# Mamba block with a routed MLP on one core: preparation steps moved between VectorE, ScalarE and GpSimd, and the convolution's taps in reverse order

### What is the reference?

```python
h = layernorm(x) * (1 + ca) + sa
z, xbc, dt = split(h @ W_in)                      # 4096 | 4096 + 2*128 | 64
xbc = silu(causal_conv1d(xbc, conv_w, conv_b))    # 4 taps
x, B, C = split(xbc)                              # 64 heads x 64 | 128 | 128
dt = softplus(dt + dt_bias)
dA_cs = cumsum(dt * A)                            # inside chunks of 128 tokens
L = exp(tril(dA_cs[i] - dA_cs[j]))
y = (C @ B.T * L) @ (dt * x) + exp(dA_cs) * (C @ state) + D * x
state = exp(dA_cs[last]) * state + B.T @ (exp(dA_cs[last] - dA_cs) * dt * x)
x = x + ga * (rmsnorm(y * silu(z)) @ W_out)
```

### What does the change do?

The reading of h out of PSUM (h0, h1), the softplus' u, the copies cs and lg0, the casts hi, mid, pa0, pa1 and the copies t0, t1 go from DVE to ACT; the high part of h is made a second time from PSUM rather than from h. The normalisation xh0 to xh3 goes from DVE to POOL. Steps get new slots (h0 and its high part in one, pt0, pt1, ct and bt later, mid, pa1 and pa2 later), `normed` goes from u = 8, 9, 11, 14 to 6, 8, 18, 22, and the residual and its store come later. The convolution takes its taps with shifts 3, 2, 1 rather than 1, 2, 3, and the addition of `edge_w` stands behind the first tap.

```diff
@@ PE (and what its reads of the bank wait for, likewise)
-                now = {8: "ht0", 9: "ht1", 10: "dt", 12: "b", 13: "c", 17: "gram", 18: "cs", 20: "last", 21: "pt0", 22: "pt1",
-                       24: "ct", 25: "bt"}
+                now = {8: "ht0", 9: "ht1", 10: "dt", 12: "b", 13: "c", 17: "gram", 18: "cs", 20: "last", 22: "pt0", 24: "pt1",
+                       25: "ct", 26: "bt"}
@@ ACT
+                if name in ("h0", "h1", "hh0", "hh1"):
+                    k = int(name[-1])
+                    act.wait_ge(*pe_pro(sc, f"ht{k}"))
...
+                    dst = h32[:, k, :] if len(name) == 2 else h_hi[:, sc % 2, k, :]
+                    inc(act.activation(dst, bs[:, :], ACT.Identity, bias=sa_t[:, k, b:b + 1], scale=ca_t[:, k, b:b + 1]))
+                elif name == "u":
+                    act.wait_ge(*act_pro(sc, "ex"))
+                    inc(act.activation(dt_u[:, :], dt_e[:, :], ACT.Identity, bias=ones[:, 0:1]))
+                elif name == "cs":
+                    act.wait_ge(*pe_pro(sc, "cs"))
+                    inc(act.activation(cs[:, :], bs[:, 0:CH * HEADS], ACT.Copy))
+                elif name == "hi":
+                    act.wait_ge(*act_pro(sc, "cs"))
+                    inc(act.activation(cs_hi[:, :], cs[:, :], ACT.Copy))
+                elif name == "pa0":
+                    act.wait_ge(*act_pro(sc, "hi"))
+                    inc(act.activation(part(0), by_group(cs_hi[:, :]), ACT.Copy))
+                elif name == "mid":
+                    act.wait_ge(*dve_pro(sc, "r"))
+                    inc(act.activation(cs_mid[:, :], cs_r[:, :], ACT.Copy))
+                elif name == "pa1":
+                    act.wait_ge(*act_pro(sc, "mid"))
+                    inc(act.activation(part(1), by_group(cs_mid[:, :]), ACT.Copy))
+                elif name == "lg0":
+                    act.wait_ge(*pe_pro(sc, "last"))
+                    inc(act.activation(logs[:, 0, :], bs[:, 0:CH * HEADS], ACT.Copy))
+                elif name in ("t0", "t1"):
...
+                    inc(act.activation(parts_t[0:NGRP // 2 * GP, half, :], bs[0:NGRP // 2 * GP, :], ACT.Copy))
...
-                now = {9: ["hh0"], 10: ["hh1"], 12: ["ex", "rawb", "tb"], 13: ["rawc", "tc"], 21: ["decays"], 24: ["ecs"], 25: ["bt"]}
+                now = {8: ["h0", "hh0"], 9: ["h1", "hh1"], 12: ["ex", "u", "rawb", "tb"], 13: ["rawc", "tc"], 18: ["cs", "hi", "pa0"],
+                       20: ["lg0", "mid", "pa1"], 21: ["decays"], 22: ["t0"], 24: ["t1"], 25: ["ecs"], 26: ["bt"]}
@@ DVE, convolution
                 if tap == 0:
                     v.wait_ge(a_tap, GT * k + i + 1)
-                    if sc % 2 == 1:
-                        if i == 0:
-                            v.wait_ge(p_edge, k - NGRP * (sc + 1) // 2 + 1)
-                        v.tensor_tensor(at[:, 0:HALO], at[:, 0:HALO], edge_w[:, GT * g + i, :], ALU.add).then_inc(d_edge, 1)
-                        v.wait_ge(d_edge, (k - NGRP * (sc + 1) // 2) * GT + i + 1)
                 else:
                     v.wait_ge(d_cv, HALO * (GT * k + i) + tap)
-                shift = tap + 1
+                    if tap == 1 and sc % 2 == 1:
+                        v.wait_ge(d_edge, (k - NGRP * (sc + 1) // 2) * GT + i + 1)
+                shift = HALO - tap
                 v.scalar_tensor_tensor(out=at[:, shift:SUP], ...).then_inc(d_cv, 1)
+                if tap == 0 and sc % 2 == 1:
+                    if i == 0:
+                        v.wait_ge(p_edge, k - NGRP * (sc + 1) // 2 + 1)
+                    v.tensor_tensor(at[:, 0:HALO], at[:, 0:HALO], edge_w[:, GT * g + i, :], ALU.add).then_inc(d_edge, 1)
@@ DVE, slots
-                now = {0: ("st0", "st1"), 1: ("st2", "st3"), 2: ("ag0", "ve"), 5: ("xh0", "xh1"), 6: ("xh2", "xh3"),
-                       8: ("h0", "h0"), 9: ("h1", "h1"), 10: ("raw", "abs"), 11: ("edge", "edge"), 12: ("u", "zz"),
-                       13: ("b0", "b2"), 14: ("den", "rec"), 15: ("c0", "c2"), 17: ("gram", "floor"), 18: ("cs", "pa0"),
-                       19: ("r", "pa2"), 20: ("lg0", "lg1"), 21: ("t0", "t0"), 22: ("t1", "t1")}
+                now = {0: ("st0", "st1"), 1: ("st2", "st3"), 2: ("ag0", "ve"), 10: ("raw", "raw"), 11: ("abs", "edge"), 12: ("zz", "zz"),
+                       13: ("b0", "b2"), 14: ("den", "rec"), 15: ("c0", "c2"), 17: ("gram", "floor"), 19: ("r", "r"), 20: ("lg1", "lg1"),
+                       21: ("pa2", "pa2")}
...
-                if u in (8, 9, 11, 14) and sc > 0:
-                    normed(sc - 1, (8, 9, 11, 14).index(u))
+                if u in (6, 8, 18, 22) and sc > 0:
+                    normed(sc - 1, (6, 8, 18, 22).index(u))
@@ POOL
+                elif name in ("xh0", "xh1", "xh2", "xh3"):
+                    c = int(name[2])
+                    pool.wait_ge(*pool_pro(sc, "rstd"))
+                    pool.tensor_scalar(x_ln[:, c, :], x_ln[:, c, :], mv[:, c, 0:1], rstd[:, c:c + 1], ALU.subtract,
+                                       ALU.mult).then_inc(p_pro, 1)
...
-                if u == 18 and sc > 0:
+                if u == 24 and sc > 0:
                     residual(sc - 1)
-                now = {9: ["hl0"], 10: ["hl1"], 16: ["l0", "l1", "l2"]}
+                now = {5: ["xh0", "xh1"], 6: ["xh2", "xh3"], 9: ["hl0"], 10: ["hl1"], 16: ["l0", "l1", "l2"]}
```

More of the change, by code:

```diff
@@ L49 @@
 PE_STEPS = ["ht0", "ht1", "dt", "b", "c", "gram", "cs", "last", "pt0", "pt1", "ct", "bt"]
[L50 to L54, removed]
+DVE_STEPS = ["st0", "st1", "st2", "st3", "ag0", "ag1", "ag2", "ag3", "ve", "raw", "abs", "edge", "zz", "b0", "b1", "b2",
+             "den", "rec", "c0", "c1", "c2", "gram", "dt", "da", "floor", "r", "lg1", "pa2"]
+ACT_STEPS = ["h0", "hh0", "h1", "hh1", "ex", "u", "rawb", "tb", "rawc", "tc", "sb", "sc", "ln", "cs", "hi", "pa0", "lg0", "mid", "pa1",
+             "decays", "t0", "t1", "ecs", "bt"]
+POOL_STEPS = ["rstd", "xh0", "xh1", "xh2", "xh3", "hl0", "hl1", "l0", "l1", "l2"]
 def adaln_mamba_moe(nc, x, w_in, conv_w, conv_b, a_row, d_col, dt_bias, norm_w, w_out, gate_t, wgu, wd, c_t, wmod,
@@ L231, in pool_pro @@
             return p_pro, sc * len(POOL_STEPS) + POOL_STEPS.index(name) + 1
+        by_group = lambda ap: ap.rearrange("p (q h) -> p q h", h=GH)
+        part = lambda a: parts[:, :, :, a, :].rearrange("p c g h -> p (c g) h")
         def heads_bc(table, c, g):
@@ L344, in store_parts @@
                 for half in range(2):
-                    sp.wait_ge(*dve_pro(sc, f"t{half}"))
+                    sp.wait_ge(*act_pro(sc, f"t{half}"))
                     sp.dma_start(parts_d[sc, half * (NGRP // 2) * GP:(half + 1) * (NGRP // 2) * GP, :],
@@ L388, in _ @@
                         load_res(sc - 1)
-                    if u == 20 and sc >= 1:
+                    if u == 25 and sc >= 1:
                         store_mid(sc - 1)
-                    if u == 24 and sc + 1 < NSUP:
+                    if u == 25 and sc + 1 < NSUP:
                         store_parts(sc + 1)
-                    if u == 26 and sc + 1 < NSUP:
+                    if u == 27 and sc + 1 < NSUP:
                         store_ecs(sc + 1)
@@ L400, in _ @@
             sp.wait_ge(p_lz, NIT)
-            sp.wait_ge(*dve_pro(NSUP - 1, "t1"))
+            sp.wait_ge(*act_pro(NSUP - 1, "t1"))
             sp.wait_ge(st_parts, 32 * NSUP)
@@ L498, in taken @@
                 sc, u = divmod(n, CH * NGRP)
-                use = {8: (dve_pro, "h0"), 9: (dve_pro, "h1"), 10: (dve_pro, "raw"), 12: (act_pro, "rawb"), 13: (act_pro, "rawc"),
-                       17: (dve_pro, "gram"), 18: (dve_pro, "cs"), 20: (dve_pro, "lg1"), 21: (dve_pro, "t0"), 22: (dve_pro, "t1"),
-                       24: (act_pro, "ecs"), 25: (act_pro, "bt")}
+                use = {8: (act_pro, "hh0"), 9: (act_pro, "hh1"), 10: (dve_pro, "raw"), 12: (act_pro, "rawb"), 13: (act_pro, "rawc"),
+                       17: (dve_pro, "gram"), 18: (act_pro, "cs"), 20: (dve_pro, "lg1"), 22: (act_pro, "t0"), 24: (act_pro, "t1"),
+                       25: (act_pro, "ecs"), 26: (act_pro, "bt")}
                 if u == 5 and sc > 0:
@@ L623, in h_turn @@
                 def h_turn(k):
-                    pe.wait_ge(*dve_pro(sc, "xh3"))
+                    pe.wait_ge(*pool_pro(sc, "xh3"))
                     for c in range(CH):
@@ L636, in pro @@
                 elif name == "dt":
-                    pe.wait_ge(*dve_pro(sc, "h1"))
+                    pe.wait_ge(*act_pro(sc, "h1"))
                     if sc == 0:
@@ L654, in pro @@
                 elif name == "last":
-                    pe.wait_ge(*dve_pro(sc, "cs"))
+                    pe.wait_ge(*act_pro(sc, "cs"))
                     mm = pe.matmul(bs[:, 0:CH * HEADS], ident_sb[:, P - 1:P].to_broadcast([P, P]), cs[:, :], start=True, stop=True)
@@ L693, in gate_rows @@
                 mm.then_inc(mod_mm, 1)
-            before = {"ht1": (dve_pro, "h0"), "dt": (dve_pro, "h1"), "b": (dve_pro, "raw"), "c": (act_pro, "rawb"),
```

(45 more changed lines are left out.)

### What did one profiled run look like?

The page is one execution under the profiler, slowest core; times in us unless marked ns, Lnnn a source line. Parts: engine busy times, 40 slices in busy tenths (PEclk is TensorE's granted clock), DMA queues, the critical chain, the costliest instruction groups (busy, mean ns, idle before and its releaser), DMA issues.

```text
span 3444.0 us, 61332 instructions
## 1 busy us (share of the span) xinstructions
PE 3176.3 (92%) x21120; PEld 2616.9 (76%) x21120; DVE 2456.6 (71%) x5217; ACT 1787.2 (52%) x3068; POOL 1846.5 (54%) x1788
## 2 busy tenths in 40 slices
PE   5989998999999899999989989999589999999999
PEld 3666776776777677677767767777489999999999
DVE  5767787888778878778877877787466555555554
ACT  2555665666665566665556656656333333333332
POOL 1666665566665566666556766666653333233233
PEclk7999999999999999999999999999799999999999
DMA  2222222322222222222223223222300000000000
GB/s 80 83 70 84 86 67 69 92 75 76 71 86 80 69 76 82 69 75 83 78 72 89 66 57 86 82 82 69 142 8 7 14 8 14 8 14 7 8 14 7
DMA packets 204374, 206.99 MB, mean 60 GB/s; under 512 B 21760, under 2 KB 160704, under 8 KB 203296
## 3 DMA queue, kind: packets, MB, share of 16 engines
q1 hardware_dynamic: 204064, 202.95, 20.2%
HBM read 187.69 MB, written 15.20 MB: 59 GB/s over the span
## 4 chain that ended last, share of the span: by engine, by line
PE 66%; DVE 21%; issue 6%; ACT 3%; POOL 3%; SPq 0%; DMA 0%; DVEq 0%; ACTq 0%; POOLq 0%
PE bank L608 7%; PE bank L450 7%; PE bank L770 6%; PE bank L771 6%; PE bank L772 6%; PE bank L452 6%; PE bank L451 6%; PE bank L571 5%; DVE x_t L1293 5%; PE bank L591 4%; PE bank L552 3%; PE bank L522 3%; PE bank L536 2%; DVE x_t L1288 1%; DVE x_t L1273 1%
## 5 line engine op out<-in xcount | busy, mean ns | idle before, releaser
L1667 POOL TENSOR_TENSOR z_t<-z_t,x_t 128x512 f32<-128x512 f32 x256 | 331.8, 1296 | 610.0 <-DVE x_t L1273 610.0
L1778 POOL TENSOR_TENSOR hid_lo<-hid,hid_hi 128x256 fp32r<-128x256 f32 x384 | 284.1, 740 | 638.9 <-ACT hid_hi L1031 638.8
L1293 DVE SCALAR_TENSOR_TENSOR x_t<-bank,cw,x_t 128x511 f32<-128x511 f32 (+2 forms) x768 | 573.2, 746 | 59.2 <-ACT x_t L895 43.8
L608 PE MATMUL bank<-wout,z_t 128*128 128x256 f32 x2048 | 492.0, 384 | 2.8 <-POOL z_t L1667 2.8
L608 PEld LDWEIGHTS bank<-wout,z_t 128*128 128x128 f32 x2048 | 389.2, 193 | 93.2 <-issue 33.8
L1041 ACT ACTIVATE hid<-bank 128x256 f32<-128x256 f32 x384 | 147.1, 383 | 596.4 <-PE bank L772 596.2
L770 PE MATMUL bank<-h_hi,wgu_hi 128*128 128x256 f32 x1536 | 442.9, 288 | 9.8 <-issue 9.8
L771 PE MATMUL bank<-h_lo,wgu_hi 128*128 128x256 f32 x1536 | 436.9, 284 | 0.0
L772 PE MATMUL bank<-h_hi,wgu_lo 128*128 128x256 f32 x1536 | 435.4, 283 | 0.0
L911 ACT ACTIVATE bank<-bank 128x512 f32<-128x512 f32 x512 | 280.1, 580 | 278.0 <-PE bank L536 276.5
L1511 DVE TENSOR_TENSOR hid<-hid,bank 128x256 f32<-128x256 f32 x384 | 161.6, 421 | 357.0 <-PE bank L772 307.1
(11 more groups left out here) (212 smaller groups left out, 7749.0 us busy)
## 6 DMA issues: line engine op xcount, KB each, us to landing
grow<-exp_cs SPq DMA_DIRECT2D x448, 128.0 KB, 3.6
wx_raw<-in_w_in SPq DMA_DIRECT2D x64, 512.0 KB, 4.3
wz_raw<-in_w_in SPq DMA_DIRECT2D x64, 512.0 KB, 4.1
wout<-w_out_norm SPq DMA_DIRECT2D x56, 512.0 KB, 3.4
wgu_raw<-in_wgu SPq DMA_DIRECT2D x4, 1536.0 KB, 14.7
x_ln<-in_x SPq DMA_DIRECT2D x8, 512.0 KB, 4.7
wout<-in_w_out SPq DMA_DIRECT2D x8, 512.0 KB, 3.7
rows_m<-cs_parts SPq DMA_DIRECT2D x256, 6.0 KB
```

Source lines behind the costliest of these rows:

```text
L608: mm = pe.matmul(bacc[c // 2][:, (c % 2) * DM:(c % 2 + 1) * DM], z_t[:, k % 2, i, c * P:(c + 1) * P], wout[:, k % 2, i, :], start=(g == 0 ...
L1293: v.scalar_tensor_tensor(out=at[:, shift:SUP], in0=bp[:, 0:SUP - shift], scalar=cw[:, GT * g + i, HALO - shift:HALO - shift + 1], in1=at[: ...
L1667: pool.tensor_tensor(z_t[:, k % 2, :, at], z_t[:, k % 2, :, at], x_t[:, k % 2, :, at], ALU.mult).then_inc(p_gate, 1)
L1778: pool.tensor_tensor(hid_lo[:, m % HIDS, :], hid[:, m % 3, :], hid_hi[:, m % HIDS, :].bitcast(F32), ALU.subtract).then_inc(ff_lo, 1)
```

### What were the times without the change?

| | |
|---|---|
| time, median of 3 runs (range) | 3444.44 us (3437.45 to 3446.56) |
| the profiled execution: its own time, its span | 3445.87 us, 3444.0 us |
| busy: PE, PEld, DVE, ACT, POOL | 92%, 76%, 71%, 52%, 54% |
| chain that ended last: PE, DVE, issue, ACT, POOL | 66%, 21%, 6%, 3%, 3% |
| granted TensorE clock, mean | 0.971 |

### Faster or slower?

Run time went down by 1.6%.

3389.77 us (median of 4 runs, 3389.14 to 3390.66) against 3443.43 us: the ratio is 0.9842, with a 95% interval of 0.9829 to 0.9855, that is 54 us less. The profiled execution has a span of 3388.8 us and a mean granted clock of 0.977.

The account below looks back on a forecast made before the run. Engines hand work on in fixed order, so a slot's extra VectorE work lengthens its group. From 3444 us, 60 for the preparation and 10 for the edge's addition come off: 3374 us, range 3335 to 3420.

Parts of the forecast that it names:

- casts and copies of the running sums: Group with gram to pa2: cs, hi, pa0, mid, pa1 leave VectorE, less a normed coming in; 4.4 us per piece.
- the addition of the edge: Convolution: placed behind the first tap, it stays on VectorE and gains 10 us of its 67.7.
- the first term: Preparation steps leaving VectorE take 8.6 us per piece off the path, 60 us for seven pieces.
- the group's 8.4 us of excess: Group with gram to pa2: its VectorE preparation steps take about this long, and all of them lie on the path.
- The first half: Per piece: 1.2 us in xh's group, 2.2 us for h1 and two normed, 0.8 us for u and the third normed.
- four new steps: On GpSimd: they should fall into its waits for the gated product, so nothing was added for them.
- The feared waits for ScalarE: ScalarE waits for TensorE in up to seven more slots, VectorE 2.51 us each: some +63 us, about 3507; slower, chance 0.07.

### Why was the prediction right, and which term was wrong?

The time lies in the forecast range (3335 to 3420 us) and 16 us above the forecast of 3374. The direction was right, and so was the reading that VectorE's preparation steps hold up the pipeline in the group of u = 16 to 19. The main cause of the 54 us is that the casts and copies of the running sums left VectorE: that part, moved alone, gave 36 us. The sum was 70 us in two terms, 60 for the preparation and 10 for the addition of the edge, and one part of the first gained nothing. That the total came out close is partly luck: the parts measured alone come to 40 us, about 14 more appear only with both, which the forecast did not have, and a range that allows a gain of 24 to 109 us is wide. In what follows, even pieces are the first halves of the sequences and odd ones the second; a piece has 32 units u, and a group is four of them.

- **The casts and copies of the running sums (cs, hi, pa0, mid, pa1), forecast at 4.4 us a piece, 31 us.** This is the main cause of the gain. With this second half of the preparation moved alone the kernel took 3410.5 us, 36 us less than before (0.9895, 0.9878 to 0.9911), of the change's 54. The group of u = 16 to 19 fell from 40.4 to 34.3 us in an even piece and from 40.2 to 36.1 in an odd one. The forecast's 4.4 us is not what its own rows add up to: the five steps take 3.7 us on the mean, and less the row of x_mid that comes in (0.7 us) that is 3.0; likewise 0.8 us for u and another such row should be 1.0. With these the first term would have been 52 us rather than 60. The true size was larger for two reasons that the forecast did not name, as it explained the group's 8.4 us of excess by VectorE's time alone (its preparation steps take 7.7 us there). In an even piece 3.3 us of the gain are VectorE's and 2.7 us come since TensorE no longer stood still behind the casts, where its clock had fallen from 1.00 to 0.50, so that the matmuls behind them took 0.63 us rather than 0.39. The Trainium skill ("TensorE: Matmul & The Clock Gate", Part 1) says that the throttled clock is the default and that activity releases it; the 0.50 after TensorE's pause agrees. In an odd piece it is 3.5 us of VectorE and 0.6 us of the wait for TensorE. And part of VectorE's time was not work: beside GpSimd's addition of the residual one cast took 2.3 us rather than 0.3 in even pieces, and in odd ones the edge's addition behind the casts took 2.2 us. Whether moving the residual alone would have won that was not run.
- **The first half (xh to GpSimd, h and u to ScalarE, other slots for the rows of x_mid), forecast at 1.2 + 2.2 + 0.8 = 4.2 us a piece, 29 us.** This is the step that failed: it gained nothing that the runs resolve. The whole preparation moved alone took 3413.9 us, its second half alone 3410.5. The forecast priced the first two groups by how much longer they were than a group of 32.0 us without preparation. That one is the shortest kind, the last group of an odd piece; the group of u = 24 to 27 of the same even piece, with none of these steps on VectorE either, takes 33.2 us. And in even pieces TensorE was busy for 33.6 of the 34.1 us and 35.2 of the 35.7 us of these two groups, against 31.9 us in the group of 32.0: their extra length was largely TensorE's own work, the sums of squares, the turning of x and the matmuls for dt. With its load unchanged no more than 0.5 us could be won in either. That TensorE is not alone at that limit was seen when half of the matmuls for dt, B and C were left out: 0.9 us less work for it shortened the second of these groups by 0.27 us. In odd pieces, which the forecast did not look at, TensorE stood idle for 3.0 of the first group's 36.7 us, and the move did win 1.3 us there. Even pieces gave it back: their first group became 0.8 us longer. Two things were seen in it. A row of x_mid comes in at u = 6, and VectorE had no room for it: with xh back on VectorE and this row left there, the group took 35.3 us. And GpSimd, whose four new steps were priced at nothing, had no idle time left in that stretch, so that VectorE waited 2.1 us for the scaled state (over the whole kernel these waits went from 2.8 to 10.6 us). The move of xh by itself was still worth something: with xh back on VectorE the kernel took 3396.5 us, about 7 us more than the change, and the traces put 6.4 us of that in this group.
- **The addition of the edge, forecast at 10 us.** Alone, the new convolution gave 7 us (0.9979, 0.9967 to 0.9990; 9 us between the medians), so the size was about right. The reason was not: the new place behind the first tap isn't what makes the addition shorter. With the taps reversed but the addition left in front of the first one, which no longer waits for it, the gain was 19 us. The addition takes 0.16 us when it begins ahead of GpSimd's instruction and up to 2.2 us when it begins behind it. The new place changed its luck, for the better in groups without preparation (1.1 us each), for the worse in odd groups with the old preparation (1.7 us in the one of u = 8 to 11).
- **The two parts together.** Alone they give 33 and 7 us; together 54. Some of the missing 14 us is seen in odd pieces: the new convolution makes the group of u = 8 to 11 longer by 1.7 us with the old preparation and shorter by 1.1 us with the new one, 2.9 us in each of three pieces. Its four additions take 3.7 us in the first case and 1.0 in the second, since they no longer begin behind a long GpSimd instruction. In odd pieces one addition in the group of u = 16 to 19 still takes 1.9 to 2.0 us in the changed kernel, and that group is 0.9 to 2.1 us longer than with the preparation alone. Where the rest of the 14 us comes from wasn't traced.
- **The feared waits for ScalarE** came in small: at u = 8, where h is made, VectorE waits 1.25 us behind ScalarE's exponentials, and over the whole kernel its waits ahead of the products with them (`mix`) grew from 45 to 66 us, where seven waits of 2.5 us a piece would have been 123 us more.

### What carries over to other kernels?

Before you price an engine's saved time by how much longer its group is, look at what the other engines do in just that group, and take the group without the work from the same kind of place. Where TensorE was busy for 98% of the group, sparing VectorE 3 to 4 us moved it by half a microsecond or the wrong way; where TensorE had stood still and its clock had fallen, 3.3 us spared were worth 6.1. Look at more than one repetition: even and odd pieces of the same kernel had different limits here. In the rows looked at here, a short VectorE instruction that was ten times its length stood behind GpSimd; find the instruction that ends with it, and measure a change of order in the whole pipeline, since a tenth of a microsecond can decide who begins first. Work given to GpSimd isn't free because GpSimd idles on the mean; look for its idle time in the slot.

### What did the runs show of the hardware?

- An addition of 128x3 elements with both inputs in SBUF took 0.15 to 2.2 us; in four traces all 79 that took over 0.6 us ended within 0.06 us of a GpSimd instruction that began ahead of them (three columns 2.21 us, behind a GpSimd instruction of 2.36 us).
- One cast of 128x256 from SBUF to SBUF (mid) took 0.29 us on VectorE in five of its eight executions and 2.32 us in the three in which it ran beside GpSimd's addition of the residual; on ScalarE it took 0.41 us on average.
- After a pause of 3.2 us TensorE's granted clock was 0.50; a 128x512 matmul took 0.63 us at that clock and 0.39 us at 1.00.
